# Twelve-batch rings, two buffers of turned one-hots in two passes, and sort constants held for the front part alone

**Profile.** The page is one execution under the profiler, slowest core; times in us unless marked ns, Lnnn a source line. Parts: engine busy times, 40 slices in busy tenths (PEclk is TensorE's granted clock), DMA queues, the critical chain, the costliest instruction groups (busy, mean ns, idle before and its releaser), DMA issues. The chain is left out here.

```text
span 5001.2 us, 58112 instructions
## 1 busy us (share of the span) xinstructions
PE 3623.6 (72%) x16423; PEld 2712.2 (54%) x16423; DVE 3410.6 (68%) x6661; ACT 2076.0 (42%) x4216; POOL 2835.2 (57%) x2961
## 2 busy tenths in 40 slices
PE   2455576644988888757888869978888799756553
PEld 1322455532446666634666658856666677444443
DVE  8876788867876666686989975579999643222225
ACT  1047444523863333244666644446666343100001
POOL 2775777757767777403767731057777211277772
PEclk9778777777987787778989979989999899877776
DMA  1101777752015454525778861177778412333334
GB/s 52 35 2 24 187 182 183 183 108 62 3 33 139 133 133 130 85 97 170 231 218 233 235 138 43 37 212 229 227 227 220 118 67 82 114 105 105 105 105 65
DMA packets 294342, 632.59 MB, mean 126 GB/s; under 512 B 70841, under 2 KB 149662, under 8 KB 290846
## 3 DMA queue, kind: packets, MB, share of 16 engines
q0 software_dynamic: 157120, 435.48, 33.7%
q1 hardware_dynamic: 136926, 193.54, 12.5%
HBM read 562.78 MB, written 66.02 MB: 126 GB/s over the span
## 5 line engine op out<-in xcount | busy, mean ns | idle before, releaser
L1043 PE MATMUL edge_sums<-edge_rows,edge_hot 128*128 128x272 f32 (+2 forms) x3712 | 1202.4, 487 | 655.2 <-issue 247.1
L1043 PEld LDWEIGHTS edge_sums<-edge_rows,edge_hot 128*128 128x128 f32 x3712 | 882.1, 246 | 902.7 <-issue 497.0
L977 POOL DMA_INDIRECT edge_rows<-kv_rows,dst_index x928 | 877.6, 946 | 623.2 <-POOLq L102 281.8
L1053 DVE TENSOR_TENSOR l_acc<-l_acc,edge_sums 128x272 f32 (+2 forms) x928 | 394.0, 425 | 264.7 <-PE edge_sums L1043 216.5
L977 POOL DMA_INDIRECT edge_rows<-rel_rows,dst_marks x464 | 438.6, 945 | 235.3 <-issue 138.3
L977 POOL DMA_INDIRECT begun_rows<-xl_rows,dst_index x464 | 443.1, 955 | 193.2 <-issue 132.5
L977 POOL DMA_INDIRECT edge_rows<-rows,src_index x464 | 438.8, 946 | 171.9 <-issue 160.0
L1308 PE MATMUL edge_own_rows<-dst_x,edge_hot_t 128*128 x1856 | 464.7, 395 | 33.0 <-ACT edge_hot_t L1007 22.9
L1308 PEld LDWEIGHTS edge_own_rows<-dst_x,edge_hot_t 128*128 128x128 f32 x1856 | 354.4, 196 | 94.6 <-issue 37.8
L1053 DVE TENSOR_TENSOR last_acc<-last_acc,edge_sums 128x256 f32 x232 | 97.7, 421 | 428.5 <-PE edge_sums L1043 428.3
L216 POOL DMA_INDIRECT table_src<-src_src_stage_all x257 | 273.2, 1063 | 178.2 <-POOLq L93 86.3
(11 more groups left out here) (473 smaller groups left out, 6944.1 us busy)
## 6 DMA issues: line engine op xcount, KB each, us to landing
edge_where<-local_dst SPq DMA_DIRECT2D x174, 256.0 KB, 4.1
rel_rows<-nodes_out SPq DMA_DIRECT2D x25, 1024.0 KB, 3.8
edge_where<-local_src SPq DMA_DIRECT2D x58, 256.0 KB, 3.7
edge_rows<-kv_rows,dst_index POOLq DMA_INDIRECT x928, 3.9
edge_lows<-low_dst SPq DMA_DIRECT2D x85, 156.2 KB, 5.5
kv_rows<-nodes_out SPq DMA_DIRECT2D x50, 260.0 KB, 2.0
edge_keys<-key_dst SPq DMA_DIRECT2D x85, 152.6 KB
edge_rows<-rows,src_index POOLq DMA_INDIRECT x464, 5.0
```

The lines of the kernel that those rows point to most:

```text
L977: pool.indirect_dma_start(out=self.rows[:, h * U + b, 0:self.width], out_offset=None, in_=self.source[:, :], in_offset=bass.IndirectOffset ...
L1043: last = nc.tensor.matmul(sums[p % len(sums)][:, 0:width], self.hot[s % 2][:, 2 * (p % 4) + i, :], self.half(s)[:, 2 * (p % 4) + i, first: ...
L1053: nc.vector.tensor_tensor(into, into, sums[p % len(sums)][:, 0:width], ALU.add).then_inc(stored, 1)
```

**Timings so far.**

| what | value |
|---|---|
| time, median of 3 runs | 5016.94 us (5005.49 to 5017.81) |
| the profiled execution's own time | 5003.02 us |
| its span | 5001.2 us |
| TensorE busy over the span | 3623.6 us (72%) |
| VectorE busy | 3410.6 us (68%) |
| GpSimd busy | 2835.2 us (57%) |
| ScalarE busy | 2076.0 us (42%) |
| VectorE busy, 2310 to 2950 us (first dot pass) | 564.49 of 640 us |
| ScalarE busy, 2310 to 2950 us | 408.27 of 640 us |
| TensorE busy, 1400 to 2050 us (summing pass) | 524.64 of 650 us, granted clock 0.80 |
| VectorE busy, 1400 to 2050 us | 429.62 of 650 us |
| one gather of `kv_rows` (GpSimd) | 946 ns mean, 464 in a pass |
| one load of the list, `edge_where<-local_dst`, to landing | 4.1 us median |

**Computes.**

```python
edge_index = jnp.stack([src, dst])
x = _layernorm(x + _L0_gnn_ref(...))     # attention summed by src
x = _layernorm(x + _L1_gnn_ref(...))     # alpha = alpha_l[src] + alpha_r[dst], segment softmax by dst
x = _layernorm(x + _L2_gnn_ref(...))     # two rounds of dot-product attention
x = _layernorm(x + _L3_gnn_ref(...))     # relations, batch norm
...
    # in each of the two rounds of _L2_gnn_ref
    scores = jnp.einsum('ehd,ehd->eh', q[dst], k[src]) * scale
    m = jax.ops.segment_max(scores, dst, num_segments=n)
    ex = jnp.exp(scores - m[dst])
    z = jax.ops.segment_sum(ex, dst, num_segments=n)
    attn = ex / z[dst]
    agg = jax.ops.segment_sum(attn[:, :, None] * v[src], dst, num_segments=n)
```

**Modification.**

`RING` goes from 10 to 12, for all three uses of `flash_pass`. The turned one-hots and their lists have a `depth` of their own: two buffers in the dot passes, three elsewhere. The constants that only the sorts and the first pass use (`ramp_b`, `before`, `above`, `upto`, `slots`) and the table `tile_of` are held by the front part and no longer to the end; `ident_b` and the operation that fills it are gone.

```diff
@@ -34,9 +34,8 @@
 HT = 8
 HALVES = PT // HT
 BATCHES = PT // U
-RING = 10
+RING = 12
 BEGUN = 4
-TB = 3
 VW = 264
 TABLE = P * PT + SPARE * ET
 assert PT % 16 == 0 and ET * EP == E
@@ -120,23 +119,28 @@
     pass
 
 
-def make_constants(nc, hold):
+def hold_constants(hold):
 
     k = Constants()
     k.ident = hold.sb("ident", [P, P])
-    k.ident_b = hold.sb("ident_b", [P, P], bf16)
     k.ramp = hold.sb("ramp", [P, P])
-    k.ramp_b = hold.sb("ramp_b", [P, P], bf16)
     k.row = hold.sb("row", [P, 1])
     k.ones = hold.sb("ones", [P, P])
-    k.before = hold.sb("before", [P, P])
-    k.above = hold.sb("above", [P, P])
-    k.upto = hold.sb("upto", [P, P])
-    k.slots = hold.sb("slots", [P, PAIRS])
     k.neg_row = hold.sb("neg_row", [P, 1])
     k.head_of, k.of_head = hold.sb("head_of", [P, 8]), hold.sb("of_head", [8, P])
     k.tile_hot, k.tile_far = hold.sb("tile_hot", [P, 16]), hold.sb("tile_far", [P, 2, 16])
     k.minus = hold.sb("minus", [8, 8])
+    return k
+
+
+def make_constants(nc, k, front):
+
+
+    k.ramp_b = front.sb("ramp_b", [P, P], bf16)
+    k.before = front.sb("before", [P, P])
+    k.above = front.sb("above", [P, P])
+    k.upto = front.sb("upto", [P, P])
+    k.slots = front.sb("slots", [P, PAIRS])
     with Phase(nc, "const") as ph:
         diff = ph.sb("diff", [P, P], i32)
         ramp_i = ph.sb("ramp_i", [P, PAIRS], i32)
@@ -157,7 +161,6 @@
         def _(dve):
             dve.wait_ge(made, 1)
             nc.vector.tensor_scalar(k.ident[:, :], diff[:, :], 0.0, None, ALU.is_equal)
-            nc.vector.tensor_scalar(k.ident_b[:, :], diff[:, :], 0.0, None, ALU.is_equal)
             nc.vector.tensor_scalar(k.above[:, :], diff[:, :], 0.0, None, ALU.is_gt)
             nc.vector.tensor_scalar(k.upto[:, :], diff[:, :], 0.0, None, ALU.is_ge)
             nc.vector.tensor_scalar(k.before[:, :], diff[:, :], 0.0, None, ALU.is_lt)
@@ -178,7 +181,6 @@
                 nc.vector.tensor_scalar(k.tile_far[:, n, :], k.ramp[:, 0:16], part[:, 1:2], -BIG, ALU.not_equal, ALU.mult)
             nc.vector.tensor_scalar(k.minus[:, :], k.ident[0:8, 0:8], -1.0, None, ALU.mult)
             nc.vector.tensor_scalar(k.of_head[:, :], turn[:, :], k.row[0:8, 0:1], None, ALU.is_equal)
-    return k
 
 
 class Scatter:
@@ -788,7 +790,7 @@
 
 
     def __init__(self, hold, rows):
-        self.tile_of, self.tile_row = hold.sb("tile_of", [P, PAIRS]), hold.sb("tile_row", [1, PAIRS], i32)
+        self.tile_row = hold.sb("tile_row", [1, PAIRS], i32)
         self.index, self.local = hold.sb("index", [P, PT], i32), hold.sb("local", [P, PT])
         self.rows = rows
 
@@ -962,10 +964,11 @@
         self.hotted, self.apart = ph.sem("hotted"), ph.sem("apart")
         self.arrived = [ph.sem(f"arrived{n}") for n in range(ring)]
 
-    def turned_buffers(self, ph, kind=fp32):
-        self.where = [ph.sb(f"where{n}", [P, HT * P], bf16) for n in range(TB)]
-        self.hot_t = [ph.sb(f"hot_t{n}", [P, HT, P], kind) for n in range(TB)]
-        self.located = [ph.sem(f"located{n}") for n in range(TB)]
+    def turned_buffers(self, ph, kind=fp32, depth=3):
+        self.depth = depth
+        self.where = [ph.sb(f"where{n}", [P, HT * P], bf16) for n in range(depth)]
+        self.hot_t = [ph.sb(f"hot_t{n}", [P, HT, P], kind) for n in range(depth)]
+        self.located = [ph.sem(f"located{n}") for n in range(depth)]
         self.distant, self.spotted = ph.sem("distant"), ph.sem("spotted")
 
     def gather(self, nc, pool, summed, begin=0, end=BATCHES):
@@ -991,20 +994,20 @@
 
     def locate(self, sp, s):
 
-        after(sp, self.spotted, s - TB + 1)
-        sp.dma_start(self.where[s % TB][:, :],
-                     self.order.rows[s * HT * P:(s + 1) * HT * P].partition_broadcast(P)).then_inc(self.located[s % TB], 16)
+        after(sp, self.spotted, s - self.depth + 1)
+        sp.dma_start(self.where[s % self.depth][:, :],
+                     self.order.rows[s * HT * P:(s + 1) * HT * P].partition_broadcast(P)).then_inc(self.located[s % self.depth], 16)
 
     def spot(self, nc, act, s, expanded):
 
         if s >= HALVES:
             return
-        where = self.where[s % TB]
-        act.wait_ge(self.located[s % TB], 16 * (s // TB + 1))
+        where = self.where[s % self.depth]
+        act.wait_ge(self.located[s % self.depth], 16 * (s // self.depth + 1))
         nc.scalar.activation(where[:, :], where[:, :], ACT.Abs, bias=self.k.neg_row[:, 0:1]).then_inc(self.distant, 1)
         act.wait_ge(self.distant, s + 1)
-        after(act, expanded, 2 * (s - TB + 1))
-        nc.scalar.activation(self.hot_t[s % TB][:, :, :].rearrange("p t e -> p (t e)"), where[:, :], ACT.Relu,
+        after(act, expanded, 2 * (s - self.depth + 1))
+        nc.scalar.activation(self.hot_t[s % self.depth][:, :, :].rearrange("p t e -> p (t e)"), where[:, :], ACT.Relu,
                              bias=self.k.ones[:, 0:1], scale=-1.0).then_inc(self.spotted, 1)
 
     def mark(self, nc, dve, s, summed, ramp):
@@ -1067,7 +1070,7 @@
     width = VW + (8 if dot else 0)
     with Phase(nc, tag) as ph:
         e = begun or Stream(ph, k, order, order.index, source, C + VW, RING, C + VW + 8)
-        e.turned_buffers(ph)
+        e.turned_buffers(ph, depth=2 if dot else 3)
         own_rows = [ph.ps(f"own_rows{n}", [P, U, C] if dot else [P, 512]) for n in range(2)]
         sums = [ph.ps(f"sums{n}", [P, 512]) for n in range(3 if dot else 4)]
         ramp_p = None if dot else ph.ps("ramp_p", [P, 512])
@@ -1303,7 +1306,7 @@
                     after(pe, multiplied, s - 1)
                 for b in range(U):
                     n = tiles[s][j % 2 * 2 + b // 2]
-                    lhs_t = e.hot_t[s % TB][:, j % 2 * U + b, :]
+                    lhs_t = e.hot_t[s % e.depth][:, j % 2 * U + b, :]
                     out = own_rows[j % 2][:, b, :] if dot else own_rows[s % 2][:, (j % 2 * U + b) * 8:(j % 2 * U + b + 1) * 8]
                     last = nc.tensor.matmul(out, lhs_t, flat_tile(own_src, n), start=True, stop=True)
                 last.then_inc(expanded, 1)
@@ -1563,7 +1566,7 @@
                 pe.wait_ge(e.spotted, s + 1)
                 after(pe, rejoined, s)
                 for b in range(HT):
-                    last = nc.tensor.matmul(own_rows[:, 6 * b:6 * b + 6], e.hot_t[s % TB][:, b, :],
+                    last = nc.tensor.matmul(own_rows[:, 6 * b:6 * b + 6], e.hot_t[s % e.depth][:, b, :],
                                             flat_tile(s_parts, tiles[b // 2]), start=True, stop=True)
                 last.then_inc(expanded, 2)
 
@@ -2770,7 +2773,7 @@
 def build(nc, t, out, scratch):
     Phase.used = []
     with Phase(nc, "all") as hold:
-        k = make_constants(nc, hold)
+        k = hold_constants(hold)
         x_dram, h_dram = scratch("x_rows", (NP, C)), scratch("h_rows", (NP, C))
         kv_rows, rel_rows = scratch("kv_rows", (NP, C + VW)), scratch("rel_rows", (NP * 8, C))
         with Phase(nc, "dst") as held:
@@ -2779,10 +2782,13 @@
             marks = Marks(held)
             self_score = held.sb("self_score", [P, NT, 8])
             with Phase(nc, "front") as front:
+                make_constants(nc, k, front)
+                order.tile_of = front.sb("tile_of", [P, PAIRS])
                 by_dst = Scatter(front, "dst", scratch("table_dst", (TABLE, 4), i32), 180, 3)
                 with Phase(nc, "src") as near:
                     by_src = Scatter(near, "src", scratch("table_src", (TABLE, 4), i32), 168, 2)
                     src_order = Order(near, scratch("local_src", (PT * P,), bf16))
+                    src_order.tile_of = near.sb("tile_of", [P, PAIRS])
                     bucket_edges(nc, k, "src", t["src"], t["dst"], by_src, src_order.tile_of, src_order.tile_row, (x, t["x"]))
                     first_layer(nc, k, t, x, scratch, by_src, by_dst, src_order, order, marks)
                 second_layer(nc, k, t, x, scratch, by_dst, order, marks, self_score, x_dram, h_dram, kv_rows)
```

**Forecast.** VectorE was taken to set the pace in the two dot passes; 40 us of its waits for gathered rows would go and a quarter return, so 5017 less 30 gives 4987 us, range 4966 to 5008 us.

**Outcome.** New time over old: 0.990, so faster.

With the change the kernel takes 4963.01 us (median of 5 runs, 4954.8 to 4968.38) against 5016.94 us (5005.49 to 5020.43): a ratio of 0.990 with a 95% interval of 0.9884 to 0.9915, 54 us less. The profiled execution has a span of 4953.0 us, 48.2 us less than the one before. In the second comparison, on another occasion, the changed kernel took 4960.52 us against 5021.57 us (0.9878, 0.9861 to 0.9895).

The account below looks back on a forecast made before the run.

Parts of the forecast that it names:

- the side: Whole kernel: faster by over 0.3% at 0.72, within 0.3% at 0.23, slower by over 0.3% at 0.05.
- The mechanism: Dot passes: with twelve batches every gather may start two batches earlier, some 9.8 us, instead of waiting for TensorE's sums.
- The sum: Whole kernel: 5017 us less 30 us is 4987 us, the gain coming from the two dot passes alone.
- the waits for gathered rows in the middle and at the end of a dot pass: First dot pass: VectorE's waits of 6.5 us in the middle and 13.3 us at the end should go.
- those at the start: First dot pass: 16.0 us of waits should stay, since the ring is not yet full and GpSimd's rate decides.
- The 40 us for both passes before anything comes back: Dot passes: 20 us of row waits saved in the first and about as much in the second.
- A quarter of the gain, 10 us: Dot passes: a quarter of the 40 us returns as waits for TensorE's expanded rows, leaving 30 us.
- The summing pass: Summing pass: gains nothing, since gathered rows are waited for only once there, 0.3 us.
- Two buffers of turned one-hots, and the moved constants: Dot passes: two buffers cost nothing, the list fetched about 20 us ahead; moved constants take out one small VectorE operation.
- the strongest way to a loss: Dot passes: late list or rewritten one-hots hold ScalarE and TensorE 0.5 us in each of 116 halves, ending near 5045 us.

Follow-up runs that it names:

- the kernel that leaves gathers out: Changed kernel with one dot gather in four left out after the twelfth batch: 4961.2 us, ratio 0.9889 to the kernel before.

**Why the forecast of the side was right and its size too small.**

The kernel got faster, by 54 us (5016.9 to 4963.0 us); 4987 us, 30 us less, had been forecast, and the measured time lies 3 us under the stated range of 4966 to 5008 us. The main cause: with a ring of ten batches GpSimd may start a gather only when TensorE has summed the batch ten before it, and so VectorE waits for rows in the two dot passes (`flash_pass` with `dot=True`). With all buffers of the change but the waits of ten, the kernel took 5013.6 us against 4960.5 us for the changed one beside it, and the dot passes 610 and 616 us against 591.5 and 590.8 us. So of the gain some 44 us is this wait in the two dot passes. The mechanism was forecast rightly; what failed is the size. The sum put at nothing two things that go with this wait, some 13 to 15 us in the two dot passes, and whatever the summing pass gives.

**Which waits go.** The forecast said that the waits for gathered rows in the middle and at the end of a dot pass go and those at the start stay. This held: in the first dot pass they were 16.0, 6.5 and 13.3 us at start, middle and end, and became 15.7, none and 1.9 us. At the start rows come as fast as GpSimd issues: the multiplications of the changed kernel begin 4.6 and 4.9 us apart in these rows of its first dot pass (start, duration, idle before), and a batch is four gathers at 1.25 us from start to start, 5 us. The 40 us for both passes before anything comes back was a little high: 34.7 us of these waits went between the kernel before and the changed one, and 31.7 us between the changed kernel with the waits of ten and with those of twelve.

```profile
2325.43 1.23 DVE L1126 TENSOR_TENSOR edge_rows<-edge_own_rows,edge_rows 128x1024 f32<-128x1024 f32 x1 [3.12 <-DMA edge_rows<-kv_rows,dst_index]
2330.00 1.23 DVE L1126 TENSOR_TENSOR edge_rows<-edge_own_rows,edge_rows 128x1024 f32<-128x1024 f32 x1 [1.02 <-DMA edge_rows<-kv_rows,dst_index]
2334.87 1.22 DVE L1126 TENSOR_TENSOR edge_rows<-edge_own_rows,edge_rows 128x1024 f32<-128x1024 f32 x1 [3.01 <-DMA edge_rows<-kv_rows,dst_index]
```

The Trainium skill, in "DMA: Bandwidth & Descriptors", section "Anatomy of one DMA — SWDGE (gpsimd) path", says that DMA engines do not wait on semaphores and that the wait happens on the issuing sequencer. The trace agrees with the second of these: GpSimd itself stands for the sums between its gathers (42.7 us in a dot pass before, 10.4 us after), and every later gather stands behind them.

**What comes back, and what was left out of the sum (failed in size).** A quarter of the gain, 10 us, was to return as waits for TensorE's expanded rows. Between the profile that the forecast was read from and that of the changed kernel it did, by 11.2 us in both passes (us, times, before and then after):

```profile
PE edge_own_rows L1308: 42.9, 69
```

```profile
PE edge_own_rows L1311: 54.1, 83
```

Yet the two passes fell by 38 us there, from 1217.1 to 1179.4 us, and not by 30. Two things that go with the waits for rows had been put at nothing. VectorE's waits for TensorE's transposed scores and for its sums fell from 7.2 us to none. And VectorE's busy time fell from 1090.0 to 1084.4 us: its neighbouring instructions overlap by some 0.08 us where nothing holds them, a wait between them loses this, and 40 of 143 waits went. In the cleanest pair, the changed kernel with the waits of ten and with those of twelve, these two gave 8.1 and 6.5 us and only 3.9 us returned, so 31.7 us of waits for rows were worth 44 us.

How much returns is thus not settled: over all profiles the waits for expanded rows were 43 to 56 us with the waits of ten (four) and 50 to 54 us with those of twelve (six, without the kernel that leaves gathers out). The kernel before had the least of the four and the shortest dot passes, 1217 us against 1225 to 1230 us, so the forecast was read from a profile that shows less to gain than most.

**The summing pass (failed).** It was to gain nothing, since there VectorE waited once for gathered rows, for 0.3 us. With twelve batches in that pass alone the kernel took 5015.7 us against 5021.1 us, an interval that holds no difference; with the waits of ten in that pass alone, 4967.0 against 4960.5 us. Over all profiles of kernels with twelve the pass took 587 to 599 us (eight profiles, mean 594 us), with ten 596 to 604 us (four, mean 600 us). The means differ by 6 us, and the ranges overlap; each single comparison is within the noise, so a gain of about 6 us is likely but not shown. That the pass is not free of its supply is shown: with eight batches it took 695 us. The step that failed is to read one row of VectorE's waits as the whole supply: in the same trace GpSimd stood 36.1 us for free slots in this pass. After the change GpSimd stood 16.8 us. The granted clock of TensorE moves this pass as well, and the two are entangled. These windows of 25 us are of the kernel before; the columns are PE, PEld, DVE, ACT and POOL busy with the instructions in brackets, the granted clock as a share of 2.4 GHz, DMA share and GB/s:

```profile
1525.00:1550.00 25.00, 20.33 (x99) 16.68 (x97) 17.39 (x35) 7.01 (x14) 18.93 (x20) 0.86 0.54 145
1550.00:1575.00 25.00, 21.68 (x78) 18.09 (x78) 14.43 (x30) 7.01 (x14) 15.54 (x17) 0.59 0.43 111
...
1900.00:1925.00 25.00, 20.48 (x78) 16.71 (x77) 14.53 (x30) 7.55 (x16) 18.89 (x20) 0.65 0.51 134
1925.00:1950.00 25.00, 21.56 (x99) 18.09 (x100) 18.37 (x35) 7.81 (x15) 15.01 (x16) 0.80 0.46 118
```

Where the clock was granted at 0.59 and 0.65 of full speed, that is partly at 1.2 instead of 2.4 GHz, TensorE did 78 multiplications in place of 99, with its busy time as before (20.3 us, then 21.7 us). GpSimd issued 17 gathers in place of 20 in the first of these windows; in the second it still issued 20, and 16 in the window behind it. In the changed kernel the lowest such window between 1525 and 2075 us has 0.72. Whether twelve batches make such dips rarer, or the profiles differ by chance, no run here settles.

**Two buffers of turned one-hots, and the moved constants.** They were to cost nothing, and 58 us was named as the strongest way to a loss. With both and rings of ten the kernel took 5023.3 us against 5021.1 us (ratio 1.0, 0.9983 to 1.0016). In the changed kernel's first dot pass ScalarE waited for the list 16.1 us in two stands, before 13.1 us in one, and not in every half. So the buffer space that they free cost nothing that these runs could see.

**What stays open.** 44 us and 6 us make 50 us; the comparisons gave 54 and 61 us. The rest is within what kernels with ten scatter from run to run (4998 to 5038 us over 23 runs of the kernel before). The pair with the waits of ten and of twelve shows the same: its two profiles differ by 55.4 us, and 11.5 us of that lie outside the dot passes, in five stretches of identical work that were each 1.6 to 2.9 us longer.

**What to carry to other kernels.**

Count a ring not only in the mean rate of its supply but in the step of the loop in which the slot comes free: the waits of eight, nine, ten, eleven and twelve batches gave dot passes of 1012, 766 to 770, 610 to 616, 595 and 590 us, so the last two batches were worth 22 us a pass and the two before them 400 us. That the step of the loop makes this jump is read from the order of the program, and the waits fit it; it was not tested apart from the number of batches. GpSimd issues the same gathers in all five, so its busy time says nothing of this. The waits do: in the first dot pass GpSimd stood 457 us for a slot with eight and 10 us with twelve, and VectorE 454 and 18 us for rows. A wait may cost more than the idle time in its row. Here 32 us of waits for rows were worth 44 us, since waits for other products of TensorE went with them and since each wait also breaks up neighbouring instructions that would overlap. And where a change frees buffer space for itself elsewhere, test that part alone; here it cost nothing that could be seen.

**What the runs showed of the hardware.**

As long as no slot holds it up, GpSimd starts one of these gathers every 1.25 us, 0.95 us busy and 0.30 us between them: with twelve batches its 464 gathers took 582.9 us from first to last start, where 464 times 1.25 is 580 us. It thus came within 3 us of its own pace without setting that of the pass, since with 360 gathers in place of 464 the pass still took 584 to 589 us.

VectorE's instructions overlap at their ends when nothing holds them, an addition and the multiplication behind it by 0.08 us. The durations of the 1608 instructions of both dot passes added up to 1184 to 1185 us with the waits of eight, ten and twelve alike, but the time in which VectorE was busy was 1099.5, 1091.1 and 1084.6 us, with 269, 149 and 103 waits.

Also unexpected was the spread: the kernel before ranged over 40 us in 23 runs, and the three kernels with the waits of ten in the dot passes over 26 to 44 us in 12 runs each; the eight sets of runs with eleven or twelve there ranged over 5 to 15 us, in 4 to 6 runs each. A part of this comes of the smaller number of runs, and no run here shows the cause of the rest.
